# Self-attention probabilities from transposed scores in a decoder layer: mask and negated maximum are added by TensorE

## What was changed

Scores are computed twice. The first set, as before with queries on the partitions, serves only for the maximum on DVE; it is now made of products over 32 rows each (four groups of two key heads), all 32 heads of both sequences in four banks. The negated maximum, as a bf16 part and a bf16 rest, is turned by PE with an identity, copied by ACT under the causal bias in `bias_t`, and one bf16 product per bank (`pick_g`) adds both to a second set of scores with keys on the partitions. ACT takes the exponential of these straight into `prob_t`. The sums are products with ones on PE; ACT forms the reciprocals as exp(-ln), and DVE multiplies the weighted values by them. The subtraction, the sum, the reciprocal and the division of the probabilities, their transposes and the copies of these fall away. `pa` takes four banks; key and query transposes share one bank, `pt`, so that each waits for the copy of the other, and the order of the final product, the key transpose and the variance in PE's queue differs. Three constant arrays more are loaded (0.5 MB). The core of the diff:

```diff
@@ -166,24 +170,20 @@
         y_rows = nc.dram_tensor("y_rows", (TILES * LANES, H), F32, kind="Internal").ap()
...
+        pa = pairs_stack.enter_context(nc.psum_tensor("pa", [128, 2048], F32))
+        pf = pairs_stack.enter_context(nc.psum_tensor("pf", [128, 512], F32))
+        pk = pairs_stack.enter_context(nc.psum_tensor("pk", [128, 512], F32))
+        px = pairs_stack.enter_context(nc.psum_tensor("px", [128, 512], F32))
+        pt = pairs_stack.enter_context(nc.psum_tensor("pt", [128, 512], F32))
...
@@ -325,59 +325,65 @@
                     pe.wait_ge(s_rope, 4 * j + 4)
                     for r in range(REP):
-                        pe.transpose(pa[:, 1024 + 128 * r:1152 + 128 * r],
+                        pe.transpose(pa[:, 1536 + 128 * r:1664 + 128 * r],
                                      qk_cos[:, :, :, :].rearrange("p a b c -> p (a b c)")[:, 128 * r:128 * r + 128], ident[:])
+                    pe.transpose(pa[:, 1024:1152],
+                                 qk_cos[:, :, :, :].rearrange("p a b c -> p (a b c)")[:, H:H + NKV], ident[:]).then_inc(s_qkt, 1)
+                def scores(j):
+                    pe.wait_ge(s_qts, j + 1)
+                    pe.wait_ge(s_kbd, j + 1)
                     pe.wait_ge(s_vbd, 4 * j + 4)
...
+                    for g in range(4):
+                        pe.matmul(pa[:, 512 * g:512 * g + 512], mask_q[:], mask_k[:].rearrange("p g m -> p (g m)"),
+                                  start=True, stop=False)
+                    for b in range(2):
+                        for rp in range(2):
+                            for g in range(4):
+                                lo, rows = 512 * g + 256 * b, slice(32 * g, 32 * g + 32)
+                                out = pa[:, lo:lo + 256].rearrange("p (i r m) -> p r i m", i=2, r=2)[:, rp]
+                                mm = pe.matmul(out, q_t[rows, b, 2 * rp:2 * rp + 2, :].rearrange("p r q -> p (r q)"),
+                                               kbd[rows, b].rearrange("p i m -> p (i m)"), start=False, stop=(b == 1 and rp == 1))
                     mm.then_inc(s_sc, 1)
...
+                def turn_shift(j):
+                    pe.wait_ge(s_shift, 2 * j + 2)
+                    for b in range(2):
                         for rp in range(2):
-                            lo = PT_BANK[t] + 256 * g + 128 * rp
-                            mm = pe.transpose(pa[:, lo:lo + 128],
-                                              prob[:, b, 8 * rp + 2 * gp:8 * rp + 2 * gp + 2, :].rearrange("p g m -> p (g m)"),
-                                              ident[:])
-                    mm.then_inc(s_pt, 1)
+                            lo = 256 * b + 128 * rp
+                            mm = pe.matmul(pa[:, lo:lo + 128], shift[:, b, :, rp], identb[:], start=True, stop=True)
+                    mm.then_inc(s_sht, 1)
+                def scores_t(j):
+                    pe.wait_ge(s_bias, j + 1)
+                    for g in range(4):
+                        pe.matmul(pa[:, 512 * g:512 * g + 512], pick_g[:, g, :], bias_t[:], start=True, stop=False)
+                    for b in range(2):
+                        for g in range(4):
+                            lo, rows = 512 * g + 256 * b, slice(32 * g, 32 * g + 32)
+                            mm = pe.matmul(pa[:, lo:lo + 256], kbd[rows, b].rearrange("p i m -> p (i m)"),
+                                           q_t[rows, b].rearrange("p r q -> p (r q)"), start=False, stop=(b == 1))
+                    mm.then_inc(s_sct, 1)
                 def weigh_values(j):
+                    pe.wait_ge(s_aexp, 2 * j + 2)
                     for b in range(2):
-                        pe.wait_ge(s_pts, 4 * j + 2 * b + 2)
                         for gp in range(4):
-                            mm = pe.matmul(pa[32 * gp:32 * gp + 32, 256 * b:256 * b + 256],
-                                           vbd[:, b, gp].rearrange("p g d -> p (g d)"), prob_t[:, b, gp, :],
+                            pe.matmul(pa[32 * gp:32 * gp + 32, 256 * b:256 * b + 256],
+                                      vbd[:, b, gp].rearrange("p g d -> p (g d)"), prob_t[:, b, gp, :], start=True, stop=True)
+                    for b in range(2):
+                        for gp in range(4):
+                            mm = pe.matmul(pa[32 * gp:32 * gp + 32, 512 + 256 * b:768 + 256 * b], ones_gd[:], prob_t[:, b, gp, :],
                                            start=True, stop=True)
                     mm.then_inc(s_pv, 1)
                 def out_proj(j):
                     pe.wait_ge(s_ot, j + 1)
                     for r in range(REP):
-                        mm = pe.matmul(pa[:, 512:1024], o_t[:, r].rearrange("p b q -> p (b q)"), wo[:, r, :],
+                        mm = pe.matmul(pa[:, 1024:1536], o_t[:, r].rearrange("p b q -> p (b q)"), wo[:, r, :],
                                        start=(r == 0), stop=(r == REP - 1))
                     mm.then_inc(s_wo, 1)
...
@@ -417,12 +423,15 @@
                     pe.matmul(pk[:, 0:512], xwk_l[:, 128 * dt:128 * dt + 128], cs[:, b, :], start=False,
                               stop=True).then_inc(s_kmm, 1)
-                def k_turn(j, u):
+                def k_turn(j, u, behind):
                     pe.wait_ge(s_kexp, 8 * j + u + 1)
-                    if due(8 * j + u):
+                    if due(behind):
+                        pe.wait_ge(s_xq, behind)
+                    elif due(8 * j + u):
                         pe.wait_ge(s_kts, 8 * j + u)
                     for t in range(4):
-                        mm = pe.transpose(pk[:, 512 + 128 * t:640 + 128 * t], k_e[:, u % 2, 128 * t:128 * t + 128], ident[:])
+                        mm = pe.transpose(pt[:, 128 * t:128 * t + 128], k_e[:, u % 2, 128 * t:128 * t + 128], ident[:])
                     mm.then_inc(s_ktr, 1)
...
@@ -456,12 +465,15 @@
                     pe.matmul(px[:, 0:512], xs[:, b, 128 * nt:128 * nt + 128], xwq_l[:], start=False,
                               stop=True).then_inc(s_qmm, 1)
-                def q_turn(j, u):
+                def q_turn(j, u, behind):
                     pe.wait_ge(s_qnorm, 8 * j + u + 1)
-                    if due(8 * j + u):
+                    if due(behind):
+                        pe.wait_ge(s_kts, behind)
+                    else:
                         pe.wait_ge(s_xq, 8 * j + u)
                     for t in range(4):
-                        mm = pe.transpose(px[:, 512 + 128 * t:640 + 128 * t], q_e[:, u % 2, 128 * t:128 * t + 128], ident[:])
+                        mm = pe.transpose(pt[:, 128 * t:128 * t + 128], q_e[:, u % 2, 128 * t:128 * t + 128], ident[:])
                     mm.then_inc(s_qtr, 1)
...
@@ -500,13 +512,17 @@
                         qj, qu = q_tile(j, u, 0)
                         tj, tu = q_tile(j, u, 2)
                         if q_runs(j, u, 2, keys, prev):
-                            q_turn(tj, tu)
+                            q_turn(tj, tu, 8 * j + u - 1 if keys or u == 0 else 0)
                         if keys:
                             k_product(j, u)
-                        if k_runs(u, keys, prev):
-                            k_turn(*k_tile(j, u))
+                        if attend and u == 5:
+                            scores_t(j + 1)
                         if q_runs(j, u, 0, keys, prev):
                             q_product(qj, qu)
+                        if prev and u == 4:
+                            final(j - 1)
+                        if k_runs(u, keys, prev):
+                            k_turn(*k_tile(j, u), 8 * j + u - 3)
                         if prev and u == 5:
                             variance(j - 1)
                         if prev:
@@ -514,24 +530,16 @@
                                 k_contract(j - 1)
                             if u == 2:
                                 k_matrix(j - 1)
-                            if u == 4:
-                                final(j - 1)
                         if attend:
                             if u == 1:
                                 qkv(j + 1)
                             if u == 2:
                                 turn_qk(j + 1)
                             if u == 3:
-                                scores(j + 1, 0)
+                                scores(j + 1)
                             if u == 4:
-                                scores(j + 1, 1)
-                            if u == 5:
-                                turn_prob(j + 1, 0)
-                                turn_prob(j + 1, 1)
+                                turn_shift(j + 1)
                             if u == 6:
-                                turn_prob(j + 1, 2)
-                                turn_prob(j + 1, 3)
-                            if u == 7:
                                 weigh_values(j + 1)
                         if prev:
...
@@ -565,32 +573,31 @@
                 def q_out(j):
                     act.wait_ge(s_qkt, j + 1)
```

(141 more changed lines are left out.)

69 lines of the change are left out of this document (13 added, 56 removed).

## What the kernel has to compute

```python
qg = q.reshape(b, NHKV, q_per_kv, s, HEAD_DIM)
scores = jnp.einsum('bkgqd,bkmd->bkgqm', qg, k) / np.sqrt(HEAD_DIM)
causal = jnp.tril(jnp.ones((s, s), dtype=bool))
scores = jnp.where(causal, scores, -jnp.inf)
attn = jax.nn.softmax(scores, axis=-1)
out = jnp.einsum('bkgqm,bkmd->bkgqd', attn, v)
out = out.reshape(b, NHQ, s, HEAD_DIM).transpose(0, 2, 1, 3).reshape(b, s, HIDDEN)
return out @ Wo
...
x = _layernorm(x + _L0_attn_ref(x, L0_attn_Wq, L0_attn_Wk, L0_attn_Wv, L0_attn_Wo), axis=-1)
x = _layernorm(x + _L0_xattn_ref(x, ctx_4096, ...), axis=-1)
x = _layernorm(x + _L0_ffn_ref(x, ...), axis=-1)
```

## Where the time went without the edit

| | |
|---|---|
| time, median of 3 runs | 767.88 us (763.19 to 768.56) |
| profiled execution, its own time | 768.16 us |
| span of the profile | 766.3 us |
| PE busy | 591.6 us (77%) |
| DVE busy | 538.8 us (70%) |
| ACT busy | 438.5 us (57%) |
| POOL busy | 248.7 us (32%) |
| mean granted TensorE clock | 0.912 |

### One profiled run, no edit

How to read it: one execution, slowest core, us unless ns; L and a number is a source line. 1 busy time by engine, 2 the same in 40 slices (tenths; PEclk the granted TensorE clock), 3 DMA queues, 4 the chain that set the end, 5 groups by cost and what they waited for, 6 DMA issues and landing times. The chain is left out here.

```text
span 766.3 us, 12935 instructions
## 1 busy us (share of the span) xinstructions
PE 591.6 (77%) x3976; PEld 376.4 (49%) x3984; DVE 538.8 (70%) x881; ACT 438.5 (57%) x838; POOL 248.7 (32%) x268
## 2 busy tenths in 40 slices
PE   3458788887986978879867672848999999999730
PEld 1234454454544544545443331327888888887300
DVE  4626789588697796886977544856877877875476
ACT  3134665666667566666666534036777777786132
POOL 1041433333333343333333120024333233230673
PEclk9878999899999999999999986768999999999955
DMA  8001010010200200931003000345899999994575
GB/s 268 0 1 55 1 56 0 15 56 1 68 0 0 68 0 14 286 97 55 0 0 111 0 15 19 109 143 201 308 325 328 333 319 336 325 315 143 161 218 194
DMA packets 31836, 94.73 MB, mean 124 GB/s; under 512 B 4992, under 2 KB 5632, under 8 KB 28096
## 3 DMA queue, kind: packets, MB, share of 16 engines
q1 hardware_dynamic: 25920, 75.77, 29.3%
q0 software_dynamic: 5888, 18.62, 7.7%
HBM read 73.66 MB, written 20.71 MB: 123 GB/s over the span
## 5 line engine op out<-in xcount | busy, mean ns | idle before, releaser
L991 POOL TENSOR_TENSOR q_e<-q_e,qrec 128x512 f32<-128x512 f32 x64 | 66.8, 1043 | 144.5 <-DVE qrec L851 142.5
L1597 DVE SCALAR_TENSOR_TENSOR w_l<-gu_raw,w_h 128x1024 f16<-128x1024 f32 x52 | 61.4, 1222 | 44.9 <-ACT w_h L1380 44.0
L1683 POOL DMA_INDIRECT xg<-x_rows,at_x x52 | 51.2, 985 | 43.0 <-POOL at_x L1680 43.0
L464 PE MATMUL px<-ident,q_e 128*128 128x128 f32 x256 | 44.0, 298 | 23.1 <-POOL q_e L991 21.8
L625 ACT ACTIVATE k_e<-pk,kmx 128x512 f32<-128x512 f32 x64 | 44.0, 688 | 23.1 <-DVE kmx L832 22.4
L653 ACT ACTIVATE x_q<-px 128x512 f32<-128x512 f32 x64 | 37.9, 592 | 31.1 <-PE px L464 15.7
L464 PEld LDWEIGHTS px<-ident,q_e 128*128 128x128 f32 x256 | 31.1, 150 | 49.8 <-POOL q_e L991 32.9
L645 ACT ACTIVATE q_e<-q_e 128x512 f32<-128x512 f32 x64 | 40.4, 632 | 24.7 <-DVE q_e L841 24.7
L1380 ACT ACTIVATE w_h<-gu_raw 128x1024 f16<-128x1024 f32 x52 | 51.8, 1045 | 0.0
L985 POOL TENSOR_TENSOR prob<-prob,arec 128x1024 f32<-128x1024 f32 x16 | 32.5, 2036 | 58.8 <-DVE arec L810 58.8
L846 DVE TENSOR_REDUCE qsum<-q_e 128x8 f32<-128x512 f32 x64 | 43.3, 676 | 8.7 <-ACT q_e L645 8.6
(11 more groups left out here) (233 smaller groups left out, 1570.9 us busy)
## 6 DMA issues: line engine op xcount, KB each, us to landing
gu_raw<-wgu_dram SPq DMA_DIRECT2D x26, 1024.0 KB, 6.3
dn_raw<-wdn_dram SPq DMA_DIRECT2D x26, 512.0 KB, 7.7
y_rows<-ysb SPq DMA_DIRECT2D x52, 192.0 KB, 6.9
y_rows<-zero SPq DMA_DIRECT2D x1, 6144.0 KB, 28.5
xt_st<-xt_dram SPq DMA_DIRECT2D x8, 256.0 KB, 2.8
ctx_st<-ctx_dram SPq DMA_DIRECT2D x8, 256.0 KB, 3.9
x_st<-x_dram SPq DMA_DIRECT2D x8, 256.0 KB, 2.9
ctxt_st<-ctxt_dram SPq DMA_DIRECT2D x8, 256.0 KB, 2.7
```

The lines of the kernel that those rows point to most:

```text
L464: mm = pe.transpose(px[:, 512 + 128 * t:640 + 128 * t], q_e[:, u % 2, 128 * t:128 * t + 128], ident[:])
L991: pool.tensor_tensor(q, q, qrec[:, u, :].unsqueeze(2).to_broadcast([128, XH, XD]), ALU.mult).then_inc(s_qnorm, 1)
L1597: dve.scalar_tensor_tensor(w_l[:, s, lo:hi], gu_raw[:, s, lo:hi], WS, w_h[:, s, lo:hi], ALU.mult, ALU.subtract).then_inc(s_gul, 1)
L1683: pool.indirect_dma_start(xg[0:LANES, q], None, x2_rows, bass.IndirectOffsetOnAxis(ap=at_x[0:LANES, q:q + 1], axis=0)).then_inc(s_ldx[q], 16)
```

## Measured

The kernel now needs 6.4% more time.

The changed kernel took 815.11 us (median of 4 runs, 813.9 to 819.59) against 767.69 us: a ratio of 1.0641, 95% interval 1.0583 to 1.0699. It is 47 us slower. The profiled execution had a span of 813.7 us and a mean granted clock of 0.892.

What follows compares the result with a forecast made beforehand. No engine alone was taken to limit the seven steady iterations; in-order queues hand work round a ring. About 1.2 us more for each of seven pairs, 8 us, with the prologue about even, gave 776 us, range 745 to 802.

Steps and rivals of the forecast that it cites:

- The ring: Shared transpose bank: each key transpose waits for ACT's query copy, in slot 4 behind the 3.65 us final product.
- the late output projection: End of the pair's iteration: output projection, at 246.16 before, starts 1 to 3 us later.
- The late chain of slots 5 to 7: Shift copy queues behind centring, second norm about 1 us later, both exponentials (2.1 us) precede the next query copy.
- the 5 us of DVE: Steady iterations: DVE nets about 5 us less work per pair; the prediction doubted that this would shorten the time.
- The work on PE: Per pair, second scores and column sums: between 1 us less and 4 us more, depending on whether 32-row products overlap.
- The prologue: Unoverlapped start of the kernel: gains and loses about as much, with more constants to load.
- The strongest other way: DVE time set slots 3 to 5; half its 5 us arrives seven times, prologue loses 3 us: about 747 us (faster: 0.36).

## Afterwards

### Why the prediction was wrong

The forecast was 776 us, with a range of 745 to 802 us; measured were 815.1 us.

**The main cause is the PSUM bank that the key and query transposes share.** Put alone into the old kernel, with the order of the slot that it needs and one copy on ACT moved, it took the time from 766.5 to 808.1 us, a loss of 41.6 us where the whole change loses 47 us; the same order with own banks took 780.9 us, so 27 us are the sharing and 14 us the changed order. With the new softmax (a quarter of its score products left out) the kernel took 832.0 us with the shared bank and 787.2 us with own banks in the same order, and PE's wait at the key transpose for the query copy fell from 58.8 to 0.0 us. In the changed kernel that wait is 59.0 us.

How much of the 47 us the bank makes in the changed kernel itself is known only in bounds, since no run has own banks and all four groups of scores at their price. The kernel with three groups and own banks is 28 us below the changed kernel and 45 us below its own control with the shared bank, whose clock was lower (0.89 against 0.94 in one iteration). The second cause is the new softmax: with three groups, own banks and the old order it took 784.6 us against 768.3 us, 16 us more.

Step by step:

- *The ring was named, but priced in one slot of eight.* The text said that each key transpose waits for the copy of the query transpose, and then charged only slot 4, where it stands behind the final product; with the late output projection the sum came to 1.2 us per pair. This is the term that failed. In a steady iteration of the changed kernel PE waits at the key transpose in five slots: 1.62, 0.95, 0.85, 3.84 and 1.72 us in slots 2, 3, 4, 6 and 7, 9.0 us in all, of which the slot that was priced has the least. Not all of it is lost, since other waits of PE went (25.8 us over the kernel ahead of the transposes of the probabilities, which are gone): the time in which PE did nothing grew by 6.6 us, from 8.4 to 15.0 us, and the iteration by 6.9 us, from 51.2 to 58.1 us. From one first norm to the next the sharing is worth 4.6 us in the old kernel (55.8 less 51.2 us) and 6.1 us with three groups of scores (59.6 less 53.5 us).
- *The clock was left out.* With the changed order alone in the old kernel PE waited hardly longer (9.0 against 8.4 us not busy in an iteration), but the granted clock was 0.94 instead of 0.97 and PE was busy for 44.1 instead of 42.8 us with as many products. With three groups of scores the shared bank cost 7.5 us in an iteration, of which 2.7 us are waiting and 4.8 us the same products at a lower clock (46.6 against 41.8 us busy, clock 0.89 against 0.97).
- *The late chain of slots 5 to 7 was right in kind and too small.* The start of the output projection, behind the final product, came 5.8 us later (30.3 against 24.5 us), where 1 to 3 us had been forecast; slots 5, 6 and 7 grew by 1.6, 4.1 and 1.5 us. In slot 6 PE stands 3.84 us behind a query copy that queues behind the two exponentials (1.92 us together), and from 255.60 to 261.31 us the granted clock was 0.50 (0.65 over the slot): two groups of value and sum products took 1.93 us each, where in the first pair, at 1.00, they took 1.05 to 1.07 us. This wait is not the bank's alone: with own banks PE waited 2.82 us in that slot for the exponentials themselves. Exponentials put before the second norm's root gave 811.4 us, so moving them brings almost nothing.
- *"I doubt that the 5 us of DVE arrives" was right.* DVE's busy time fell by about 6 us, from 41.2 to 35.0 us in an iteration, and the iteration grew. (The 47 us with 37.8 us of DVE, from which the prediction starts, are a stretch that is 4.2 us shorter than an iteration.) Slot 2, with the smaller masked-key product (0.41 instead of 1.21 us), gave 0.8 us. Slot 4 gave 1.8 us, but slot 3 took them: both maxima now run there.
- *The work on PE was in the bounds.* 1 us less to 4 us more was forecast; an iteration has 43.1 us busy against 42.8 us before. Products on 32 rows do overlap, as far as these runs show it: the first scores took 1.17 us for 32 passes on four row groups, as long for 24 on three, and 2.06 us for 32 with the fourth group on the rows of the third, all at a granted clock of 1.00.
- *The prologue was put at nothing.* It gained 2.3 us (48.0 against 50.3 us). The division on POOL, 3.76 us for two, and copies went from it; no run tries them alone.
- *The strongest other way*, that the DVE time was the limit and half of it would arrive, did not happen: with own banks, the old order and fewer products the new softmax still took 784.6 us against 768.3 us. PE was not busy for 11.3 us of an iteration there, against 8.4 us. Beyond that the length followed the clock: three iterations of that kernel in a row took 54.8, 51.8 and 53.5 us at granted clocks of 0.94, 1.00 and 0.97, with PE not busy for 11.3 us in each. The part behind the last first norm grew by 5.9 us; no run shows the cause of that.

### What to carry to other kernels

When a change needs one more PSUM bank, price where the bank comes from first: two streams that each went PE, ACT, PE at their own pace become one ring through a shared bank. Go through every slot of the round, and not only the one that looks worst; here PE waited at the shared bank in five slots of eight, and the slot that had been priced was the cheapest of them.

A wait is not its price. Compare whole iterations, and split each into the time in which the engine is busy and the time in which it is not: here PE waited 9.0 us at the shared bank in an iteration that was 6.9 us longer, and with 12 us of this waiting taken out of the kernel 4 us came back at most, while the granted clock fell from 0.93 to 0.90 and PE was busy for longer with as many products.

In an experiment that frees a bank by leaving work out, run the kernel with that work left out and the bank still shared beside it. The difference to that control was 45 us and the difference to the changed kernel 28 us, and the clock was not the same in the two; report both. An edit that kept the number of products but put a quarter of them on the rows of another quarter cost an estimated 22 us, about as much as the effect that it was to show.

### What the runs showed of the hardware

- Products on 32 rows in four row groups overlapped. The 16 of the first scores (32 records in the trace, here called passes, of 128 columns each) took 1.17 us in one iteration of the changed kernel, and 24 passes on three row groups took 1.17 us as well; with the fourth group moved onto the rows of the third, 32 passes took 2.06 us, all three at a granted clock of 1.00. So eight passes on each row group took as long on four groups as on three, and 16 passes on one of the groups took 1.8 times as long. The 16 passes of the transposed scores, of 256 columns, took 1.15 us on four row groups at a clock of 1.00, and 3.40 us with the fourth group on the rows of the third, where the clock was 0.56.
- Less work on PE made a longer kernel: with a quarter of the score products left out the changed kernel went from 815.1 to 832.0 us (ratios 1.0641 and 1.0809). In one iteration the granted clock was 0.89 of full speed instead of 0.94, the transposed scores took 2.08 us for 12 passes (clock 0.50) instead of 1.15 us for 16 (1.00), and the output projection 5.40 us (0.68) instead of 3.70 us (1.00); it took 5.40 us at 0.68 with own banks and three groups too. No run shows what made the clock fall.
- In one kernel a lower clock went into the time in full. Three iterations in a row of the kernel with three groups, own banks and the old order (columns: stretch, length, busy PE, PEld, DVE, ACT, POOL, clock, DMA share, GB/s):

```profile
200.62:255.37 54.75, 43.46 (x283) 23.40 (x282) 34.97 (x64) 31.51 (x66) 14.65 (x14) 0.94 0.08 24
255.37:307.15 51.78, 40.49 (x283) 22.45 (x282) 34.99 (x65) 31.50 (x66) 14.65 (x14) 1.00 0.08 24
307.15:360.63 53.48, 42.16 (x283) 23.04 (x282) 34.99 (x65) 31.50 (x66) 14.64 (x14) 0.97 0.43 139
```

  The products are the same, the iterations differ by up to 2.97 us, and so does PE's busy time.
- The addition of the second norm on DVE, both inputs in SBUF, ran with the POOL division (234.42 to 236.68 us) beside it in the kernel before, from 235.07 to 237.23 us. All eight, in the kernel before:

```profile
L875 DVE TENSOR_TENSOR y<-y,xres x8: 691/2158/2272, 131.1 to 467.3; 128x512 f32<-128x512 f32 x8
```

and in the kernel after, which has no such division on POOL:

```profile
L885 DVE TENSOR_TENSOR y<-y,xres x8: 691/692/694, 135.9 to 513.7; 128x512 f32<-128x512 f32 x8
```

  (shortest, median, longest in ns). In the kernel before, the addition ended 0.55 us after the POOL instruction beside it, and the last two of the eight, which have no self-attention beside them, took 0.69 us; in the kernel after, the median fell from 2158 to 692 ns. No run takes the division on POOL away alone. This gain of 1.5 us per pair had not been forecast; the iteration grew all the same.
